# Group statistics of a normalisation: transposes and an aggregate on VectorE in place of two averaging matmuls

**Trace summary.** One profiled execution on the slowest core, in us unless ns is written; L12 is line 12 of the kernel. 1 busy time (PEld: TensorE's weight loads), 2 busy tenths in 40 slices (PEclk: granted clock), 3 DMA queues, 4 the chain that ended last, 5 costly groups with the idle time before them and its releaser, 6 DMA issues.

```text
span 252.4 us, 3483 instructions; the slowest of 8 cores (249.7 to 252.4 us)
## 1 busy us (share of the span) xinstructions
PE 236.9 (94%) x1108; PEld 195.1 (77%) x1108; DVE 174.9 (69%) x249; ACT 131.2 (52%) x173; POOL 11.7 (5%) x13
## 2 busy tenths in 40 slices
PE   6378999998999999999999999999999999999992
PEld 6356788875888888888888888888888888888781
DVE  2448688899887675968787875969556855587302
ACT  0044458888657446565556536664555645562100
POOL 0010013720000100000000100000000000000000
PEclk9779999999999999999999999999999999999999
DMA  5910006488472409871574318361674267448553
GB/s 131 296 72 1 0 3 149 78 226 214 63 190 47 122 1 207 229 177 54 114 207 74 108 15 221 99 138 31 134 198 81 90 143 186 91 120 206 86 115 134
DMA packets 16785, 30.63 MB, mean 121 GB/s; under 512 B 1664, under 2 KB 3712, under 8 KB 16768
## 3 DMA queue, kind: packets, MB, share of 16 engines
q1 hardware_dynamic: 16768, 30.42, 50.5%
HBM read 9.44 MB, written 4.19 MB: 54 GB/s over the span
## 4 chain that ended last, share of the span: by engine, by line
PE 69%; DMA 11%; DVE 6%; issue 5%; ACT 3%; SPq 3%; DVEq 1%; ACTq 0%
PE ps_scores L597 10%; PE ps_scores L599 10%; PE ps_scores L598 9%; PE ps_out L597 9%; PE ps_out L599 8%; PE ps_out L598 8%; DMA y<-x 6%; PE ps_task L597 5%; PE ps_task L598 4%; PE ps_task L599 4%; DMA x_sb<-x 3%; DMA moved<-flipped 2%; SPq L310 2%; PE ps_scores L696 2%; ACT probs L392 1%
## 5 line engine op out<-in xcount | busy, mean ns | idle before, releaser
L489 DVE TENSOR_REDUCE neg_max<-ps_scores 128x1 f32<-128x1024 f32 x32 | 39.1, 1221 | 33.2 <-PE ps_scores L599 33.2
L392 ACT ACTIVATE probs<-ps_scores,neg_max 128x1024 f32<-128x1024 f32 x32 | 35.7, 1115 | 50.1 <-DVE neg_max L489 50.0
L597 PE MATMUL ps_scores<-h_hi,mix_hi 128*128 128x512 f32 x128 | 50.3, 393 | 2.4 <-DVE mix_lo L478 2.3
L399 ACT ACTIVATE probs<-probs,row_inv 128x1024 f32<-128x1024 f32 x32 | 36.9, 1154 | 25.8 <-DVE row_inv L494 25.8
L599 PE MATMUL ps_scores<-h_hi,mix_lo 128*128 128x512 f32 x128 | 50.2, 393 | 0.0
L598 PE MATMUL ps_scores<-h_lo,mix_hi 128*128 128x512 f32 x128 | 50.1, 392 | 0.0
L597 PE MATMUL ps_out<-pT_hi,val_hi 128*128 128x512 f32 x112 | 44.5, 398 | 0.3 <-DVE pT_lo L484 0.3
L599 PE MATMUL ps_out<-pT_hi,val_lo 128*128 128x512 f32 x112 | 44.1, 394 | 0.0
L598 PE MATMUL ps_out<-pT_lo,val_hi 128*128 128x512 f32 x112 | 44.0, 393 | 0.0
L484 DVE TENSOR_TENSOR pT_lo<-moved,pT_hi 128x1024 fp32r<-128x1024 f32 x32 | 38.1, 1195 | 3.2 <-ACT pT_hi L364 3.2
L512 DVE STREAM_TRANSPOSE flipped<-probs 128x1024 f32<-128x1024 f32 x32 | 39.5, 1234 | 0.8 <-ACT probs L399 0.8
(11 more groups left out here) (68 smaller groups left out, 253.6 us busy)
## 6 DMA issues: line engine op xcount, KB each, us to landing
moved<-flipped SPq DMA_DIRECT2D x60, 256.0 KB, 4.6
y<-x SPq DMA_DIRECT2D x8, 512.0 KB, 7.7
out<-y SPq DMA_DIRECT2D x7, 512.0 KB, 5.8
x_sb<-x SPq DMA_DIRECT2D x2, 1024.0 KB, 7.2
x_sb<-x SPq DMA_DIRECT2D x4, 256.0 KB, 5.0
y<-x SPq DMA_DIRECT2D x1, 1024.0 KB, 10.1
moved<-flipped SPq DMA_DIRECT2D x8, 128.0 KB, 3.0
flipped<-qkv_w SPq DMA_DIRECT2D x1, 512.0 KB, 7.8
```

The costliest lines, as they stand in the source:

```text
L392: nc.scalar.activation(probs[:, s].rearrange("p (d j a) -> p d j a", d=QUARTERS, a=Q), by_quarter, ACT.Exp, bias=neg_max[:, s:s + 1], accu ...
L399: nc.scalar.mul(probs[:, s], probs[:, s], row_inv[:, s:s + 1]).then_inc(scaled, 1)
L489: nc.vector.tensor_reduce(neg_max[:, g % 2:g % 2 + 1], ps_scores[:, g % 2], AX_X, ALU.max, negate=True).then_inc(max_ready, 1)
L597: nc.tensor.matmul(dst, w_hi, m_hi, start=start, stop=False)
```

**Timings so far.**

| | before |
|---|---|
| time, median of 3 runs | 254.33 us (254.24 to 255.18) |
| span of the profiled execution, slowest core (core 6) | 252.4 us (cores 249.7 to 252.4) |
| PE busy | 236.9 us, 94% |
| DVE busy | 174.9 us, 69%, 249 instructions |
| ACT busy | 131.2 us, 52% |
| POOL busy | 11.7 us, 5% |

**Task.**

```python
# x: (32, 256, 32, 32)
mu = xg.mean(axis=(2, 3, 4)); var = xg.var(axis=(2, 3, 4))      # xg: (B, 8, 32, H, W)
h = ((xg - mu) * jax.lax.rsqrt(var + EPS)).reshape(B, C, H, W) * w + b
q, k, v = split(einsum('oc,bchw->bohw', qkv_w, h))
attn = softmax(einsum('bnc,bcm->bnm', q, k) * C ** (-0.5), axis=-1)
out = einsum('bnm,bmc->bnc', attn, v)
return x + einsum('oc,bchw->bohw', proj_w, out) + proj_b
```

**Patch.** The two averaging matmuls per image go, with their "mean" and "var" tasks, and so does the averaging matrix; a zeroed tile of the same size now serves the ten warming matmuls. Channel mean and variance are written as columns of 32x32 blocks; VectorE transposes the blocks, so that the 32 channels of a group lie along one partition's free axis, aggregates them with a fixed 1.0 as count ahead of each pair, adds EPS, and after the power spreads mean and rstd over 32 columns and transposes them back. The other changes of the diff follow from that: no task of the list is anything but a product.

```diff
-        group_mean = sb("group_mean", [P, P])
+        warm = sb("warm", [P, P])
 
         x_sb = sb("x_sb", [P, CT, N])
         bn = sb("bn", [P, CT, HALVES, 6])
-        chan = sb("chan", [P, CT, 2])
-        mu = sb("mu", [P, CT])
-        dev = sb("dev", [P, CT])
-        spread = sb("spread", [P, CT])
-        var_eps = sb("var_eps", [P, CT])
-        minus_half = sb("minus_half", [P, CT])
-        rstd = sb("rstd", [P, CT])
+        chan = sb("chan", [P, 2, Q])
+        members = sb("members", [P, 3, Q])
+        group = sb("group", [P, 2])
+        var_eps = sb("var_eps", [P, 1])
+        minus_half = sb("minus_half", [P, 1])
+        rstd = sb("rstd", [P, 1])
+        spread = sb("spread", [P, 2, Q])
+        back = sb("back", [P, 2, Q])
+        mu = back[:, 0]
         gain = sb("gain", [P, CT])
...
-            if i == norm_step(b):
-                return [("mean", b + 1), product]
-            if i == norm_step(b) + 1:
-
-                return [product, ("var", b + 1)] if b == 0 else [("var", b + 1), product]
             return [product]
...
                                        ).then_inc(bn_ready, 1)
                 dve.wait_ge(bn_ready, HALVES * (CT * c + t + 1))
-                nc.vector.bn_aggr(chan[:, t], bn[:, t]).then_inc(chan_ready, 1)
-
-            def group_stats(c, ps_mean):
-                dve.wait_ge(mean_done, c + 1)
-                nc.vector.tensor_tensor(dev[:], chan[:, :, 0], ps_mean, ALU.subtract).then_inc(dev_ready, 1)
-                dve.wait_ge(dev_ready, c + 1)
-                for t in range(CT):
-                    nc.vector.scalar_tensor_tensor(spread[:, t:t + 1], dev[:, t:t + 1], dev[:, t:t + 1],
-                                                   chan[:, t, 1:2], ALU.mult, ALU.add).then_inc(spread_ready, 1)
-                nc.vector.tensor_copy(mu[:], ps_mean).then_inc(mu_ready, 1)
-
-            def group_var(c, ps_var):
-                dve.wait_ge(var_done, c + 1)
-                nc.vector.tensor_scalar(var_eps[:], ps_var, EPS, None, ALU.add).then_inc(var_ready, 1)
+                nc.vector.bn_aggr(chan[:, :, t], bn[:, t]).then_inc(chan_ready, 1)
+
+            def group_stats(c):
+
+                dve.wait_ge(chan_ready, CT * (c + 1))
+                nc.vector.transpose(members[:, 1:3], chan[:]).then_inc(members_ready, 1)
+                dve.wait_ge(members_ready, c + 1)
+                nc.vector.bn_aggr(group[:], members[:].rearrange("p k q -> p q k")).then_inc(group_ready, 1)
+                dve.wait_ge(group_ready, c + 1)
+                nc.vector.tensor_scalar(var_eps[:], group[:, 1:2], EPS, None, ALU.add).then_inc(var_ready, 1)
+                nc.vector.tensor_copy(spread[:, 0], group[:, 0:1].broadcast_to([P, Q])).then_inc(spread_ready, 1)
 
             def group_scale(c):
                 dve.wait_ge(vectors_loaded, DMA_INC)
                 dve.wait_ge(rstd_ready, c + 1)
-                nc.vector.tensor_tensor(gain[:], rstd[:], gain_w, ALU.mult).then_inc(gain_ready, 1)
+                nc.vector.tensor_copy(spread[:, 1], rstd[:].broadcast_to([P, Q])).then_inc(spread_ready, 1)
+                dve.wait_ge(spread_ready, 2 * (c + 1))
+                nc.vector.transpose(back[:], spread[:]).then_inc(mu_ready, 1)
+                dve.wait_ge(mu_ready, c + 1)
+                nc.vector.tensor_tensor(gain[:], back[:, 1, 0:CT], gain_w, ALU.mult).then_inc(gain_ready, 1)
...
                 nc.vector.reciprocal(row_inv[:, g % 2:g % 2 + 1], row_sum[:, g % 2:g % 2 + 1]).then_inc(inv_ready, 1)
 
             def drain_tasks(g):
+                b, i = divmod(g, KB)
+                if b + 1 < B and i == norm_step(b):
+                    group_stats(b + 1)
                 for task in tasks_of(g):
-                    if is_product(task):
-                        task_low(task)
-                    elif task[0] == "mean":
-                        group_stats(task[1], bank_of(task)[:, 0:CT])
-                    else:
-                        group_var(task[1], bank_of(task)[:, 0:CT])
...
-            nc.vector.memset(group_mean[:], 0.0).then_inc(mean_zeroed, 1)
-            dve.wait_ge(mean_zeroed, 1)
-            for k in range(P // GROUP):
-                members = slice(k * GROUP, (k + 1) * GROUP)
-                nc.vector.memset(group_mean[members, members], 1.0 / GROUP).then_inc(const_ready, 1)
+            nc.vector.memset(warm[:], 0.0).then_inc(const_ready, 1)
+            nc.vector.memset(members[:, 0], 1.0).then_inc(members_zeroed, 1)
+            nc.vector.memset(chan[:], 0.0).then_inc(members_zeroed, 1)
+            dve.wait_ge(members_zeroed, 2)
 
             for t in range(CT):
                 channel_stats(0, t)
-            group_stats(0, ps_out[:, 0, 0:CT])
-            group_var(0, ps_out[:, 1, 0:CT])
+            group_stats(0)
...
-            def mean_over_groups(c, dst):
-                pe.wait_ge(chan_ready, CT * (c + 1))
-                nc.tensor.matmul(dst, group_mean[:], chan[:, :, 0], start=True, stop=True).then_inc(mean_done, 1)
-
-            def var_over_groups(c, dst):
-                pe.wait_ge(spread_ready, CT * (c + 1))
-                nc.tensor.matmul(dst, group_mean[:], spread[:], start=True, stop=True).then_inc(var_done, 1)
-
...
                         last = chunk_product(out_banks(half)[:, t], half, m, t)
                     last.then_inc(last_tile_done, 1)
 
-            def fold(dst, left, right, first=None):
+            def fold(dst, left, right):
                 for c in range(CT):
                     for t in range(CT):
                         last = nc.tensor.matmul(dst[:, c], qkv_rows[:, left + t, c * P:(c + 1) * P], right[:, t],
                                                 start=(t == 0), stop=(t == CT - 1))
-                        if c == t == 0 and first:
-                            first()
                 return last
 
 
 
-            pe.wait_ge(const_ready, P // GROUP)
+            pe.wait_ge(const_ready, 1)
             for _ in range(WARM):
-                nc.tensor.matmul(ps_task[:, 0, 0:P], group_mean[:], group_mean[:], start=True, stop=True)
-            mean_over_groups(0, ps_out[:, 0, 0:CT])
+                nc.tensor.matmul(ps_task[:, 0, 0:P], warm[:], warm[:], start=True, stop=True)
             pe.wait_ge(qk_loaded, DMA_INC)
-            fold(ps_fold[:, 0], 0, qkv_rows[:, CT:2 * CT],
-                 lambda: var_over_groups(0, ps_out[:, 1, 0:CT])).then_inc(mixw_done, 1)
+            fold(ps_fold[:, 0], 0, qkv_rows[:, CT:2 * CT]).then_inc(mixw_done, 1)
             pe.wait_ge(v_loaded, DMA_INC)
             pe.wait_ge(proj_loaded, DMA_INC)
             fold(ps_fold[:, 1], 2 * CT, projT).then_inc(valw_done, 1)
```

More of the change, by code:

```diff
@@ L143, in attention_block @@
         stored = [sem("stored_0"), sem("stored_1")]
-        mean_zeroed = sem("mean_zeroed")
+        members_zeroed = sem("members_zeroed")
         const_ready = sem("const_ready")
@@ L151, in attention_block @@
         chan_ready = sem("chan_ready")
-        mean_done = sem("mean_done")
-        dev_ready = sem("dev_ready")
+        members_ready = sem("members_ready")
+        group_ready = sem("group_ready")
         spread_ready = sem("spread_ready")
         mu_ready = sem("mu_ready")
-        var_done = sem("var_done")
         var_ready = sem("var_ready")
@@ L224, in attention_block @@
         place = {task: k for k, task in enumerate(order)}
[L225 to L229, removed]
+        count = {task: k + 1 for k, task in enumerate(order)}
         def emptied(task):
-            if is_product(task):
-                return task_lo, count[task]
-            return (mu_ready, task[1] + 1) if task[0] == "mean" else (var_ready, task[1] + 1)
+            return task_lo, count[task]
         def bank_of(task):
@@ L348, in tasks_high @@
                 for task in tasks_of(g):
-                    if is_product(task):
-                        task_high(task)
+                    task_high(task)
             def norm_high(c, t):
@@ L496, in drain_tasks @@
             def drain_tasks(g):
+                b, i = divmod(g, KB)
+                if b + 1 < B and i == norm_step(b):
+                    group_stats(b + 1)
                 for task in tasks_of(g):
-                    if is_product(task):
-                        task_low(task)
-                    elif task[0] == "mean":
-                        group_stats(task[1], bank_of(task)[:, 0:CT])
-                    else:
-                        group_var(task[1], bank_of(task)[:, 0:CT])
+                    task_low(task)
             def flip(g):
@@ L612, in run_task @@
                 bank = bank_of(task)
[L613 to L616, removed]
                 odd = task[1] % 2
```

**Estimate beforehand.** After the start, TensorE, 94% busy, was taken to bound the kernel. Start 0.2, first step 0.9 and other images 0.7 made 1.8 us, less 0.3 for waits surfacing elsewhere: 252.8 us, range 251.6 to 254.2.

**Effect.** Run time went down by 0.85%.

| | before | changed | ratio (95% interval) |
|---|---|---|---|
| first set of runs, median | 254.33 us | 252.56 us | 0.9915 (0.9886 to 0.9943) |
| second set, same kernel again | 253.80 us | 252.28 us | 0.9934 (0.9911 to 0.9957) |

The change makes the kernel faster by 1.5 to 1.8 us by the medians. The interval of the second set allows 1.1 to 2.3 us (253.80 times 1 less its ends).

The account below looks back on a forecast made before the run.

Parts of the forecast that it names:

- the first step: First step: TensorE's idle 0.61 us for the second image's statistics and the 0.35 us average both go, about 0.9 us.
- Start, predicted 0.2 us: Up to the first fold's end: variance matmul gone from the fold, VectorE's shorter chain bringing nothing; gain 0.2 us.
- the 0.1 us that the prediction saw ahead of the fold: Before the first fold: without the averaging matmul it could begin when its weights arrive, about 10.7; gain near 0.1 us.
- Later images, predicted 0.7 us for five matmuls: Remaining five averaging matmuls, each shifting the next product by 0.13 or 0.14 us; removing them gives 0.7 us.
- VectorE, predicted 0.3 us more per image in its slack: VectorE pays two transposes, a larger aggregate and two copies for four short operations: 0.3 us more per image, in slack.
- The way in which the time could have come out slower: Longer VectorE sequence delays a task bank's drain and the row sum's reciprocal; TensorE waits; 255.8 us, chance of slower 0.05.

Follow-up runs that it names:

- new start alone: Changed kernel with only the first image's statistics on VectorE, the other three images' by averaging matmuls as before: 253.16 us against 253.80, ratio 0.9976.
- new steps alone: Changed kernel with the first image's statistics by averaging matmuls as before, the other three images' on VectorE: 252.66 us, ratio 0.9953.

**Why the prediction came out right in the total, and where its sum was wrong.**

The prediction was 252.8 us, range 251.6 to 254.2, from a sum of 1.8 us less 0.3. Measured were 252.56 and, a second time, 252.28 us. The total was right, and partly by luck: the largest term of the sum, 0.9 us for the first step, brought nothing, and what stood in for it were a start worth twice its price and time that no term of the sum held.

**The main cause of the gain** is TensorE time that the averaging matmuls took in two places. At the start it is the variance matmul inside the fold of the weights: fold to first mix product fell from 7.8 or 7.9 to 7.35 us, and putting one such matmul back into the changed kernel made it 7.73 again. For the third and fourth image it is four averaging matmuls: the ninth to the last scores product took 158.13 us in place of 158.64. With the new start alone the kernel took 253.16 us, with the new steps alone 252.66, with both 252.28, against 253.80 before.

**Start, predicted 0.2 us: mis-sized, measured 0.4 to 0.6.** The reasoning held: VectorE's shorter chain disappears behind ScalarE's table load, which waits for the fold, and the gain lies in the fold. But the variance matmul was priced at 0.2 us, from no row. (With the 0.1 us that the prediction saw ahead of the fold its pieces make 0.3 us, where the sum carries 0.2. The fold began at 10.2 to 11.3 us before and at 9.7 to 11.1 after, so the traces cannot tell a shift of 0.1.) One matmul put back moved the table load from 3.84 to 4.26 us after the fold's first matmul where the whole fold ran at the slow clock, so it cost 0.42. The real one cost the same, or 0.57 (4.41 less 3.84) where it also waited for VectorE. Both passes and their weight loads run in a stretch where the granted clock is 0.50, the 1.2 GHz level. Granted clock by stretch before the change, core 6:

```profile
2.00:6.00 4.00, 3.87 (x20) 1.00 0.84 192
6.00:10.00 4.00, 0.24 (x3) 0.87 0.98 292
11.00:12.00 1.00, 1.00 (x4) 0.50 1.04 312
```

The same line's instructions before the change, in the first fold and in the second, right behind it (duration in ns: min, median, max):

```profile
L696 PE MATMUL ps_scores<-flipped x8: 634/634/774, 10.8 to 14.4; 128*128 128x256 f32 x8
...
L696 PE MATMUL ps_scores<-moved,flipped x8: 379/380/634, 14.8 to 16.8; 128*128 128x256 f32 x8
```

The ten warming matmuls ran at 1.00, then TensorE stood nearly idle for 4 us, and the fold ran at half clock: 634 ns for what takes 380 at the full one. The Trainium skill, "TensorE: Matmul & The Clock Gate", Part 1, says that the throttled state is the default and that activity releases it; this trace agrees. A price taken from the warm stretches does not hold in the fold.

**First step, predicted 0.9 us: the step that failed.** The prediction said that the idle 0.61 us and the averaging matmul of 0.35 us go, "and nothing there waits for more than the tasks already had". They do go: the second scores product began 4.24 us after the first in place of 5.29. But the change put work on VectorE in the same stretch, and VectorE then set the pace. The engine's rows on core 1, at the first image's third `neg_max` (the maximum of a step's scores) and behind it, before (second trace):

```profile
35.06 1.23 DVE L489 TENSOR_REDUCE neg_max<-ps_scores 128x1 f32<-128x1024 f32 x1 [0.50 <-PE ps_scores L599]
...
37.37 0.12 DVE L462 TENSOR_TENSOR gain<-rstd,norm_vectors 128x2 f32<-128x2 f32 x1
37.59 1.53 DVE L467 TENSOR_SCALAR y<-y,mu,gain 128x1024 f32<-128x1024 f32 x2
```

and after:

```profile
34.42 1.21 DVE L479 TENSOR_REDUCE neg_max<-ps_scores 128x1 f32<-128x1024 f32 x1
...
36.96 0.24 DVE L450 STREAM_TRANSPOSE back<-spread 128x64 f32<-128x64 f32 x1
37.31 0.16 DVE L452 TENSOR_TENSOR gain<-back,norm_vectors 128x2 f32<-128x2 f32 x1
37.58 1.54 DVE L457 TENSOR_SCALAR y<-y,back,gain 128x1024 f32<-128x1024 f32 x2
```

Counted from the first scores product, as medians of eight cores, VectorE's third maximum began at 12.17 us in place of 12.65: it no longer waited for TensorE. The second image's centring (`y`) began at 15.32 in place of 15.18, as a copy and a transposition now stand ahead of it. So the 0.48 us that TensorE's lead gave VectorE were spent by VectorE's own new operations, and it came out 0.14 us late. The chain of waits of the changed kernel, core 1, runs from there through VectorE and ScalarE, with TensorE in no link:

```profile
36.96 0.26 DVE back L450
...
38.30 0.81 DVE y L457
...
40.34 0.62 ACT h_hi L345
...
54.75 1.20 ACT probs L381 x2
```

TensorE's matmuls stand end to end over that stretch and look like the bound, because it runs ahead of the chain. It reached the seventh step up to 1.2 us early, and waited for the second image's low part on GpSimd, and again at the ninth scores product:

```profile
51.07 0.47 PE L583 MATMUL ps_task<-h_hi,mixw_hi 128*128 128x512 f32 x1 [0.81 <-POOL h_lo L406]
57.54 0.47 PE L583 MATMUL ps_scores<-h_hi,mix_hi 128*128 128x512 f32 x1 [0.69 <-DVE mix_lo L468]
```

With GpSimd's two additions of the bias left out that first wait vanished, and the lead was lost two steps later at the second one, which grew to 1.90 to 2.51 us. From first to ninth scores product every kernel needed 35.8 to 35.9 us (only the first trace of before shows more), with the averaging matmuls or without. A sign was there in the trace of before: a wait of 1.2 us for `mix_lo` at the change of images, behind DMA, ScalarE and VectorE, says that a lead of TensorE counts only as far as these pass it on. Whether a shorter sequence on VectorE would have kept some of the 0.48 us until the ninth scores product was not tried.

**Later images, predicted 0.7 us for five matmuls: mechanism right, sizes shifted.** The fifth lies in the first image and gives nothing. The other four gave more than the 0.13 to 0.14 us read from the starts of neighbouring rows: the two steps that hold the third image's took 14.01 us in place of 14.38 with only the start new, 0.19 us for each. Of the 0.76 us, 0.5 are left from ninth to last scores product, because some steps without averaging matmuls are 0.01 to 0.03 us longer. That is not the cost of the statistics: the kernel with the new start alone and the one with the new steps alone are one file but for two constants, and there the same stage took 158.84 and 158.02 us, so the whole 0.8 us.

**VectorE, predicted 0.3 us more per image in its slack: measured 0.7, and in the first image there was no slack.** Two groups of the changed kernel (mean ns of one behind the comma):

```profile
L440 DVE BATCH_NORM_AGGREGATE group<-members 128x2 f32<-128x96 f32 x4 | 2.4, 589 | 0.4
...
L438 DVE STREAM_TRANSPOSE members<-chan 128x64 f32<-128x64 f32 x4 | 0.9, 235 | 0.1
```

The prediction's sum had this term at nothing. In the first image it took back what VectorE had gained from TensorE, and the stage grew by 0.1 us. In the later images TensorE sets the pace and it cost nothing. The way in which the time could have come out slower, a TensorE wait of a microsecond or more per image behind the longer VectorE sequence, did not happen in any image.

**What stays open.** The stages add up to 1.15 us against the second trace of before and 1.45 against the first; the timed runs say 1.5 to 1.8. With the new steps alone the stages give 0.5 to 0.8 us, and the timed runs 1.1. What is left is not in any stage of the traces. One candidate was the averaging matmul ahead of the fold, which tied the fold to the arrival of the first image: on the slowest core of the second trace of before it started at 11.22 us, where the changed kernel's latest in two traces were 10.86 and 11.12. But with the new start alone, which lacks that matmul too, one core started at 11.27. Also open is the stage between first mix and first scores product: 4.23 us before and 4.05 to 4.07 in all kernels with either part of the change, so it belongs to neither part alone. That 0.2 us was in no term of the prediction.

**What to carry to other kernels.**

A busy engine is not yet the bound. Where a wait of that engine ends a stage, find which chain ends it; time saved on the engine between two such points can come back as a longer wait at the second. Where work moves from one engine to another, look at both in the same stretch: VectorE's new operations took back what the earlier scores had given it, although VectorE was busy for only 71% of the span. Price a small operation at the clock of the stretch where it stands: one float32 matmul of two columns was worth 0.19 us in the warm steps, and 0.2 to 0.6 us inside a product that ran at half clock for most or all of its time.

**What the runs showed of the hardware.**

The record of the granted clock isn't always complete: in the run with one matmul put back into the fold, cores 1, 2, 5 and 7 show 1.00 throughout the first fold, while its matmuls take a median of 634 ns there, as under 0.50; on cores 1 and 2 it is 379 ns right behind it. The durations decide.

A longer wait can cost more than its length. With GpSimd's two additions of the bias left out TensorE was busy for only 1.5 to 2.6 of the 3 us from 54 to 57 us, and on seven of eight cores the granted clock then went to 0.50 for some 3 us, although the longest single wait was 1.90 to 2.51 us; those cores took 1.2 us more until the last scores product. On the eighth core, with as empty a stretch and a wait of 2.36 us, it stayed at 1.00.

VectorE arriving earlier met GpSimd at work. On core 1 the subtraction that makes `pT_lo`, which reads two operands from SBUF, ran beside GpSimd's `h_lo` and took 1.82 us (1.42 to 1.95 on the eight cores); with less work on GpSimd, whose operation was then over, it took 1.18 us (the same operation and core in both timelines, first the changed kernel):

```profile
50.76 1.82 DVE L474 TENSOR_TENSOR pT_lo<-moved,pT_hi 128x1024 fp32r<-128x1024 f32 x1
...
49.12 2.38 POOL L406 TENSOR_TENSOR h_lo<-y,h_hi 128x1024 fp32r<-128x1024 f32 x1
```

```profile
50.46 1.18 DVE L471 TENSOR_TENSOR pT_lo<-moved,pT_hi 128x1024 fp32r<-128x1024 f32 x1
...
46.04 3.19 POOL L403 TENSOR_TENSOR h_lo<-y,h_hi 128x1024 fp32r<-128x1024 f32 x1 [2.27 <-ACT h_hi L345]
```

The Trainium skill, "GPSIMD Engine Reference", Specifications, says that GpSimd shares its SBUF interfaces with VectorE and that instructions with two SBUF inputs contend. The two durations agree with it. Which of the two grew was, in these rows, the one that started second: in the last row GpSimd's `h_lo` began 0.26 us after VectorE's previous `pT_lo` (45.78 us, 1.18 us long) and took 3.19 us, where it takes 2.38 above. The longer `pT_lo` set VectorE's next maximum back, from 30.33 to 30.91 us after the first scores product (medians), but not the ninth scores product.
